# A dominant-bin gate over 16 images: bins decided on VectorE, one sigmoid per step, and TensorE's program as one loop

**Profiler page.** One profiled execution on the slowest core, in us unless ns is written; L12 is line 12 of the kernel. 1 busy time (PEld: TensorE's weight loads), 2 busy tenths in 40 slices (PEclk: granted clock), 3 DMA queues, 4 the chain that ended last, 5 costly groups with the idle time before them and its releaser, 6 DMA issues.

```text
span 3731.8 us, 185928 instructions
## 1 busy us (share of the span) xinstructions
PE 3176.9 (85%) x80944; PEld 2447.0 (66%) x80944; DVE 3320.4 (89%) x5169; ACT 3320.3 (89%) x2818; POOL 0.9 (0%) x5
## 2 busy tenths in 40 slices
PE   6879898998889889798898889889798997989855
PEld 6867676776767667676676667667676776767611
DVE  8989999999989889899898989999898998989833
ACT  6679998998989889898898989999898998989866
POOL 0000000000000000000000000000000000000000
PEclk9999999999999999999999999999999999999966
DMA  3368787887878778787787878878787787878787
GB/s 122 112 167 243 230 237 226 223 239 219 243 206 236 225 212 239 205 237 226 213 239 213 246 205 229 226 226 242 204 238 225 221 236 200 242 213 228 211 200 180
DMA packets 259542, 810.44 MB, mean 217 GB/s; under 512 B 29312, under 2 KB 29696, under 8 KB 226432
## 3 DMA queue, kind: packets, MB, share of 16 engines
q1 hardware_dynamic: 259200, 806.05, 76.9%
HBM read 537.50 MB, written 268.44 MB: 216 GB/s over the span
## 4 chain that ended last, share of the span: by engine, by line
PE 32%; DVE 25%; issue 25%; ACT 17%; ACTq 1%; DVEq 0%; DMA 0%; SPq 0%
PE counts L521 17%; DVE onehot_h L389 8%; PE pre L560 7%; PE logit L575 7%; DVE onehot_l L389 7%; ACT gate L284 6%; ACT att L333 4%; ACT hidden L292 3%; DVE high L467 2%; DVE x L406 2%; DVE att L490 2%; ACT raw L300 2%; PE diag L533 1%; DVE quanta L456 1%; DVE low L454 1%
## 5 line engine op out<-in xcount | busy, mean ns | idle before, releaser
L521 PEld LDWEIGHTS counts<-onehot_l,onehot_h 128*128 128x128 fp8e5 x65536 | 1977.5, 99 | 303.4 <-issue 296.1
L521 PE MATMUL counts<-onehot_l,onehot_h 128*128 128x64 fp8e5 x65536 | 2044.2, 194 | 126.7 <-issue 91.1
L389 DVE TENSOR_SCALAR onehot_h<-high 128x2048 uint16<-128x2048 uint16 x2048 | 1292.4, 683 | 55.3 <-issue 32.6
L406 DVE TENSOR_TENSOR x<-x,gate 128x1024 f32<-128x1024 f32 x512 | 624.1, 1219 | 315.1 <-ACT gate L284 309.9
L560 PE MATMUL pre<-att,w_part 64*64 64x512 bf16 x6144 | 480.8, 415 | 401.9 <-DVE att L490 271.0
L292 ACT ACTIVATE hidden<-pre,norm 128x1024 f32<-128x1024 f32 x512 | 664.3, 1297 | 164.4 <-PE pre L560 163.0
L284 ACT ACTIVATE gate<-logit,norm 128x1024 f32<-128x1024 f32 x512 | 665.1, 1299 | 29.9 <-PE logit L575 29.4
L389 DVE TENSOR_SCALAR onehot_l<-low 128x2048 uint16<-128x2048 uint16 x1024 | 658.0, 686 | 0.0
L575 PE MATMUL logit<-hidden,w 64*64 64x512 f32 x4096 | 591.2, 647 | 3.5 <-ACT gate L284 1.4
L333 ACT ACTIVATE att<-x,edge 128x2048 int16<-128x2048 f32 x256 | 538.6, 2104 | 0.0
L300 ACT ACTIVATE raw<-counts 128x512 f32<-128x512 f32 x512 | 352.2, 688 | 198.1 <-PE counts L521 184.3
(11 more groups left out here) (39 smaller groups left out, 365.4 us busy)
## 6 DMA issues: line engine op xcount, KB each, us to landing
x<-in_x SPq DMA_DIRECT2D x256, 1024.0 KB, 5.8
x<-in_x SPq DMA_DIRECT2D x512, 512.0 KB, 6.5
out_y<-x SPq DMA_DIRECT2D x1024, 256.0 KB, 4.2
keys<-in_keys SPq DMA_DIRECT2D x1, 256.0 KB, 2.7
sel<-in_sel SPq DMA_DIRECT2D x1, 128.0 KB, 2.5
pick<-in_pick SPq DMA_DIRECT2D x1, 65.0 KB, 1.9
ident<-in_ident SPq DMA_DIRECT2D x1, 64.0 KB, 1.9
w_rest<-in_w1t SPq DMA_DIRECT2D x1, 32.0 KB, 1.9
```

The costliest lines, as they stand in the source:

```text
L389: return V.tensor_scalar(dst, src.rearrange("p (t u) -> p t u", u=U), abs(by), mask, op, ALU.bitwise_and)
L406: V.tensor_tensor(cols, cols, gate[s][:, :], ALU.mult).then_inc(s_product, 1)
L521: last = T.matmul(counts[h][:, WN * g:WN * (g + 1)], oh[:, WM * at:WM * (at + 1)], ol[:, WN * at:WN * (at + 1)], start=t % PACK == 0, stop ...
```

**Timings so far.**

| what | value |
|---|---|
| time, median of three runs | 3723.3 us |
| time of the profiled execution | 3733.79 us |
| span of the profiled execution | 3731.8 us |
| granted TensorE clock, mean | 0.953 |
| PE busy | 3176.9 us (85%), 80944 instructions |
| PE weight loads busy | 2447.0 us (66%) |
| VectorE busy | 3320.4 us (89%) |
| ScalarE busy | 3320.3 us (89%) |
| DMA data queue, share of 16 engines | 76.9% |
| instruction queues q8 and q14 | 3.18 MB and 1.21 MB |
| chain that ended last | PE 32%, VectorE 25%, issue 25%, ScalarE 17% |
| att evictions by ScalarE between 1000 and 3000 us | 142 (one per step) |

**Reference program.**

```python
# x: (16, 64, 256, 256) f32; conv1_w 64x64, conv2_w 1x64, two batch norms with given mean and variance
flat = x.reshape(B * C, H * W)
in_range = (flat >= 0.0) & (flat <= 255.0)
idx = jnp.clip((flat * (256 / 255.0)).astype(jnp.int32), 0, 255)
hist = jnp.zeros((B * C, 256)).at[rows, idx].add(in_range)
dominant = hist.argmax(axis=-1).reshape(B, C)          # one bin per image and channel
att = (jnp.floor(x).astype(jnp.int32) != dominant[:, :, None, None])
a = relu(bn1(einsum('bchw,oc->bohw', att, conv1_w) + conv1_b))
a = sigmoid(bn2(einsum('bchw,oc->bohw', a, conv2_w) + conv2_b))   # one gate per pixel
return x * a                                            # spread over the 64 channels
```

**Patch.**

- TensorE runs one pair body for all images between the first and the last. The transpose of best and the matmul that spread the bins are gone from it.
- VectorE decides the bins in one chain: it turns best with its own transpose, reduces, extracts the bin and writes edge in four pieces of 32 partitions.
- conv2 writes its logits compactly: each half of a step has one used column of 32, and both halves accumulate into one 128 x 512 tile of PSUM (four blocks of 32 partitions, rows 0 and 1 in use).
- ScalarE takes one sigmoid of 128 x 512 per step, into slim.
- TensorE spreads slim over 64 partitions with constant weights (widen), four float32 matmuls for each half, into a gate tile in PSUM that VectorE's product reads.
- Lags: load, att and conv1 one step earlier, product one half later. Steps alternate between the channels' lower and upper half. diag and totals share a PSUM bank.

```diff
@@ -38,10 +38,11 @@
 L_HIST = 4
 L_LATE = 5
 L_TOTALS = 6
-L_LOAD2 = 21
-L_HALVES = 22
-L_CONV = 23
-L_OUT = 24
+L_LOAD2 = 20
+L_HALVES = 21
+L_CONV = 22
+L_OUT = 23
+L_LAST = 24
...
@@ -86,8 +87,8 @@
 class Pair:


-    def __init__(self, r, rep, image=None):
-        self.r, self.rep, self.image = r, rep, image
+    def __init__(self, r, rep):
+        self.r, self.rep = r, rep

...
@@ -104,24 +105,18 @@
     end = images * many
     for r in range(4):
         body(Pair(r, r))
-    with eng.Fori(4, many + 2) as r:
+    with eng.Fori(4, many + 3) as r:
         body(Pair(r, 4))
-    body(Pair(many + 2, many + 2, 1))
     body(Pair(many + 3, many + 3))
-    with eng.Fori(many + 4, 2 * many + 2) as r:
+    with eng.Fori(many + 4, end + 2) as r:
         body(Pair(r, many + 4))
-    if images > 2:
-        with eng.Fori(2, images) as n:
-            body(Pair(n * many + 2, 2 * many + 2, n))
-            with eng.Fori(3, many + 2) as r:
-                body(Pair(n * many + r, 2 * many + 3))
-    body(Pair(end + 2, end + 2, images))
+    body(Pair(end + 2, end + 2))
     with eng.Fori(end + 3, end + many + 3) as r:
         body(Pair(r, end + 3))
     body(Pair(end + many + 3, end + many + 3))


-def build(nc, x, w1t, w2r, par, ident_in, keys_in, pick_in, sel_in, gather_in, out, bin_scale):
+def build(nc, x, w1t, w2r, par, keys_in, sel_in, gather_in, widen_in, out, bin_scale):
     fp32, bf16, fp16 = mybir.dt.float32, mybir.dt.bfloat16, mybir.dt.float16
     fp8, u16, i16, i32 = mybir.dt.float8e5, mybir.dt.uint16, mybir.dt.int16, mybir.dt.int32
...
-        gate = [sb(f"gate{i}", [P, SUB], fp32) for i in range(2)]
-
-        ident = sb("ident", [P, P], fp32)
+        slim = [sb(f"slim{i}", [P, 512], fp32) for i in range(2)]
+
...
-        w2 = sb("w2", [P, C], fp32)
+        w2 = sb("w2", [P, 2, 32], fp32)
+        widen = sb("widen", [P, 2, C], fp32)
...
         counts = [pb(f"counts{i}", [P, HCOLS], fp32) for i in range(2)]
-        totals = pb("totals", [P, 512], fp32)
-        diag = pb("diag", [P, 512], fp32)
+        picked = pb("picked", [P, 512], fp32)
+        diag, totals = picked[:, 0:DCOLS], picked[:, DCOLS:2 * DCOLS]
         pre = pb("pre", [P, SUB], fp32)
-        logit = pb("logit", [P, SUB], fp32)
+        logit = pb("logit", [P, 512], fp32)
+        gate = pb("gate", [P, SUB], fp32)

...
@@ -276,13 +270,13 @@
                     hist, late, prep = oc.exists(j, L_HIST, n1), oc.exists(j, L_LATE, n1), oc.exists(j, L_PREP, n1)
                     conv, last = oc.exists(j, L_CONV, n1), oc.exists(j, L_OUT, n1)

-                    def sigmoid(s, lag):
-                        e = oc.count(j, lag)
-                        act.wait_ge(s_conv2, e * 2 + (s + 1))
-                        if oc.at_least(j, lag, 1):
-                            act.wait_ge(s_product, e * 2 + (s - 1))
-                        A.activation(gate[s][:, :], logit[:, :], ACT.Sigmoid,
-                                     scale=norm[:, 5:6], bias=norm[:, 1:2]).then_inc(s_gate, 1)
+                    def sigmoid():
+                        e = oc.count(j, L_OUT)
+                        act.wait_ge(s_conv2, e * 2 + 2)
+                        if oc.at_least(j, L_OUT, 2):
+                            act.wait_ge(s_gate, e * 2 - 2)
+                        A.activation(slim[(j - L_OUT) % 2][:, :], logit[:, :], ACT.Sigmoid,
+                                     scale=norm[:, 5:6], bias=norm[:, 1:2]).then_inc(s_slim, 1)

                     def relu(s):
                         e = oc.count(j, L_CONV)
...
@@ -312,7 +306,7 @@
                     if conv:
                         relu(0)
                     if last:
-                        sigmoid(1, L_OUT)
+                        sigmoid()
                     if prep:
                         if oc.at_least(j, L_PREP, 2):
                             act.wait_ge(s_onehots, ip - 1)
@@ -322,12 +316,11 @@
                         evict(0, L_HIST)
                     if conv:
                         relu(1)
-                        sigmoid(0, L_CONV)
                     if oc.exists(j, L_HALVES, n1):
                         e, k = oc.count(j, L_HALVES), buf2(j, L_HALVES)
                         act.wait_ge(x2_in[k], (oc.o + ((j - L_HALVES - k) // STEPS + 1)) * 32)
                         if oc.image is not None and j == L_HALVES % STEPS:
-                            act.wait_ge(s_edge, oc.image)
+                            act.wait_ge(s_edge, oc.image * (P // R))
                         if oc.at_least(j, L_HALVES, 2):
                             act.wait_ge(s_conv1, e * 2 - 2)
...
@@ -403,7 +393,7 @@
                         e, k = oc.count(j, lag), buf2(j, lag)
                         dve.wait_ge(s_gate, e * 2 + (s + 1))
                         cols = x2[k][:, SUB * s:SUB * (s + 1)]
-                        V.tensor_tensor(cols, cols, gate[s][:, :], ALU.mult).then_inc(s_product, 1)
+                        V.tensor_tensor(cols, cols, gate[:, :], ALU.mult).then_inc(s_product, 1)

                     def high_words(first, end):
...
@@ -433,20 +423,21 @@
                                 out=by_part(sums, a), in0=by_part(sums, a), scalar=unit, in1=by_part(keys, a),
                                 op0=ALU.mult, op1=ALU.add).then_inc(s_key, 1)
                         dve.wait_ge(s_key, oc.image * 2)
-                        if oc.rep > QUADS + 1:
-                            dve.wait_ge(s_bestT, oc.image - 1)
                         V.tensor_reduce(best[0:TROWS, :], sums[0:TROWS, :, :], axis=AX.X, op=ALU.max).then_inc(s_best, 1)
-                    if decide and j == 2:
-                        m2 = oc.image * 2 - 2
-                        dve.wait_ge(s_spread, oc.image)
-                        V.tensor_tensor(spread[:, :], bins, pick[:, P:P + SLOTS], ALU.mult)\
-                            .then_inc(s_edge2, 1)
-                        dve.wait_ge(s_edge2, m2 + 1)
-                        V.tensor_reduce(dom[:, :], spread[:, :], axis=AX.X, op=ALU.add).then_inc(s_edge2, 1)
-                        dve.wait_ge(s_edge2, m2 + 2)
+                        dve.wait_ge(s_best, oc.image)
+                        V.transpose(turned[:, :], best[:, :]).then_inc(s_turned, 1)
+                        dve.wait_ge(s_turned, oc.image)
+                        V.tensor_reduce(kmax[:, :], turned[:, :].rearrange("r (s m) -> r s m", s=SLOTS),
+                                        axis=AX.X, op=ALU.max).then_inc(s_kmax, 1)
+                        dve.wait_ge(s_kmax, oc.image)
+                        V.tensor_scalar(kbin[:, :], kmax[:, :], 255, 255, ALU.bitwise_and, ALU.bitwise_xor)\
+                            .then_inc(s_kbin, 1)
+                        dve.wait_ge(s_kbin, oc.image)
                         if oc.rep > QUADS + 1:
                             dve.wait_ge(s_halves, oc.image * ITEMS - ITEMS)
-                        V.tensor_scalar(edge[:, :], dom[:, :], -2.0, -0.5, ALU.mult, ALU.add).then_inc(s_edge, 1)
+                        for q in range(P // R):
+                            V.tensor_scalar(edge[R * q:R * (q + 1), :], kbin[:, q % 2:q % 2 + 1], -2.0, -0.5,
+                                            ALU.mult, ALU.add).then_inc(s_edge, 1)
                     if prep:
                         dve.wait_ge(s_quanta, ip + 1)
                         if oc.at_least(j, L_PREP, 2):
...
                         high_words(4, 6)
-                    if last:
-                        product(1, L_OUT)
+                    if oc.exists(j, L_LAST, n1):
+                        product(1, L_LAST)
                     if hot:
                         high_words(6, NH)
                     if prep:
@@ -466,20 +457,8 @@
                         dve.wait_ge(s_field, ip + 1)
                         V.tensor_tensor(high[bp][:, :], high[bp][:, :], quanta[:, :].bitcast(u16),
                                         ALU.logical_shift_left).then_inc(s_high, 1)
-                    if decide and j == 1:
-                        m4 = oc.image * 4 - 4
-                        dve.wait_ge(s_bestT, oc.image)
-                        V.tensor_reduce(kmax[:, :], turned[:, 0:TROWS].rearrange("r (s m) -> r s m", s=SLOTS),
-                                        axis=AX.X, op=ALU.max).then_inc(s_dec, 1)
-                        dve.wait_ge(s_dec, m4 + 1)
-                        V.tensor_copy(kint[:, :], kmax[:, :]).then_inc(s_dec, 1)
-                        dve.wait_ge(s_dec, m4 + 2)
-                        V.tensor_scalar(kbin[:, :], kint[:, :], 255, 255, ALU.bitwise_and, ALU.bitwise_xor)\
-                            .then_inc(s_dec, 1)
-                        dve.wait_ge(s_dec, m4 + 3)
-                        V.tensor_copy(kval[:, :], kbin[:, :]).then_inc(s_dec, 1)
-                    if conv:
-                        product(0, L_CONV)
+                    if last:
+                        product(0, L_OUT)
                     if hot:
                         dve.wait_ge(s_low, ih + 1)
...
```

(107 more changed lines are left out.)

**Outcome.** Run time went up by 1.4%.

The changed kernel takes 3776.24 us (median of 4 runs, 3771.91 to 3779.51), against 3721.22 us for the kernel before (median of 4). The ratio is 1.0144, 95% interval 1.0119 to 1.0169: 1.4% slower. The profiled execution has a span of 3777.7 us (before 3731.8 us), 45.9 us more; the medians differ by 55.0 us.

A forecast was written before the change was run, and what follows sets the result against it. VectorE was taken as the bound between image switches before, TensorE after the change. 3723 - 300 (switch stalls gone) + 220 (gates spread) = 3643 us, with loop entries about 3650 us, range 3575 to 3770.

The forecast's parts named there:

- One loop removes TensorE's stalls at image switches: TensorE at image switches: straight bodies' instructions must be brought in anew; one loop for all images has no such bodies.
- That is worth 300 us: TensorE's switch stalls: about 1.3 us per step, 20 us per image; 232 steps x 1.3 us = 300 us away.
- Spreading the gates gives back 220 us: TensorE's step: two added groups of 0.97 us put it 0.95 us above VectorE's 12.8; 232 x 0.95 = 220 us.
- TensorE becomes the bound: Each step: TensorE at 13.75 us replaces VectorE, at 12.8 us, as the bound.
- The rival in which the 32-row products don't overlap: TensorE's spread groups take 1.8 us or more, a step 15.3 us, kernel about 4010 us; slower overall had 0.16.
- stalls that stay in the one loop: Other way to a slower result: stalls remain in TensorE's one loop, kernel near 3800 us; no chance of its own.
- TensorE's step is 13.75 us: TensorE per step: about 11.7 us of own work plus 1.9 for spreading gives 13.6, with some hand-over 13.75 us.
- The bins' short operations, 2 us per image, fall into VectorE's slack: VectorE deciding the bins: about 2 us per image of short operations, absorbed by its new slack.
- A step averages 14.1 us before: Kernel before, 1000 to 3000 us: 142 steps of 14.1 us each, the basis for the switches' cost per step.
- ScalarE's lost sigmoids are off the path: ScalarE loses a full sigmoid and a half, about 1.6 us per step, but is then off the path.

**Why the prediction was wrong.**

The prediction was 3650 us, 2% faster; the kernel takes 3776 us and is 1.4% slower. The main cause: spreading the gates puts two float32 groups of 1.02 us into every step of TensorE, which had 11.7 us of work in a step of 12.8. TensorE's step is now 14.16 us long, above the 13.97 us that the kernel before averaged with all its stalls. With these two groups in bfloat16, 0.34 us each and nothing else changed, the kernel takes 3498.5 us; with the old gates put back it takes 3562.5 us.

- "One loop removes TensorE's stalls at image switches": right. Written-out bodies for the switches, put back into the changed kernel, cost 236 us and raise the instruction queue from 0.41 to 3.42 MB, and a run of like matmuls is broken off for 2.45 us in its middle.
- "That is worth 300 us" (1.3 us in each of 232 steps): too large when taken alone. One loop and the new decision of the bins, with the old gates, bring 167 us. In each image VectorE keeps a stop of about 2.4 us, likely for its own code, and 2.9 us for deciding the bins, and a step averages 13.27 us instead of 12.8. In the changed kernel that hardly shows, as TensorE is slower than VectorE anyway.
- "Spreading the gates gives back 220 us": it cost 214 us on top of that kernel, but this agreement is luck. TensorE's step is 0.41 us longer than predicted, and the step that it is counted from is 0.47 us longer too.
- "TensorE becomes the bound": right, 91% of the chain that ended last and 97.9 of 98 us busy. The rival in which the 32-row products don't overlap, with 1.8 us or more for a spread group and 4010 us in all, did not come: a spread group takes 1.02 us and a logit group 0.99 us, so its four products share the time as those of logit do. The measured 3776 us lies near the 3800 us forecast for "stalls that stay in the one loop", but not by that way: what is left of them on TensorE is one wait of 1.43 us per image.
- "TensorE's step is 13.75 us" (11.7 us of its own, 1.9 us for the spreading, 0.11 us for hand-overs): this is the step that failed. It measured 14.16 us, 0.41 us more, and 238 x 0.41 = 98 us of the missing 126. The distances that were added came from a kernel in which pre and logit had one tile shape. Now every group has another shape than its neighbour. From start to start, pre to logit grew from 0.68 to 0.77 us, logit to the next from 0.95 to 0.99, and the spread group took 1.02 instead of 0.97; twice in a step that is 0.36 us. Writing conv2's products with 32 columns in the kernel with the old gates, and nothing else, reproduces the 0.77 and the 0.99; why the spread group takes 1.02 us was not taken apart. Another 0.09 us per step comes from a wait that was not foreseen. There is one gate tile in PSUM, so the next spread waits until VectorE's product has read it. When VectorE decides the bins, its product comes late and TensorE stands still once per image. TensorE's timeline of the changed kernel at a switch shows it:

```profile
2242.06 1.22 DVE L396 TENSOR_TENSOR x<-x,gate 128x1024 f32<-128x1024 f32 x1
...
2243.38 1.09 PE L572 MATMUL gate<-slim,widen 32*64 32x512 f32 x8 [1.43 <-issue]
```

  The wait of 1.43 us is booked as "issue", but it ends 0.1 us after the product does. "The bins' short operations, 2 us per image, fall into VectorE's slack" was therefore not quite right: they take 2.9 us and hold TensorE up. Another 0.04 us is the return of the loop: from start to start, the counts group before the return takes 3.92 us instead of 3.84, once in a pair of steps. These parts are 0.49 us; less the 0.11 us allowed for hand-overs they give 0.38 of the 0.41 us.
- "A step averages 14.1 us before": this came from 1000 to 3000 us of the kernel before. That stretch has 143 of ScalarE's att instructions and not 142, but the first and the last of them are 142 steps apart, 14.07 us each, so 14.1 holds there. Over the whole middle it was 13.97 us, and (14.1 - 13.97) x 237 = 31 us of expected gain was never there. 98 + 31 is the miss, to within 3 us.
- "ScalarE's lost sigmoids are off the path": right. ScalarE's busy time fell by 335 us, it has 1% of the chain that ended last, and TensorE has no idle time in which to wait for it (97.9 of 98 us busy).

The forecast rested on the difference of two large terms, 300 us gained and 220 us lost. An error of 71 / 238 = 0.3 us in TensorE's step was enough to turn its sign.

**What to carry to other kernels.**

When work moves to an engine, compare its whole step afterwards with the average step of now, stalls included, and not with the undisturbed one; here 2.04 us moved onto an engine with 1.1 us to spare. A matmul that only copies values over partitions costs as much as a real one of the same type and columns, so give it the narrowest type that the result allows. On TensorE, keep repeated code in one loop body where a body of its own would be entered anew each time (17 us per image here), and put matmul groups of the same tile shape next to each other; take group lengths from rows in which the neighbours have the shapes of the new order.

**What the runs showed of the hardware.**

- ScalarE's recorded durations grow while it is never idle, and its pace doesn't. The timeline of ScalarE in the kernel before, on both sides of an idle time:

```profile
2124.53 1.56 ACT L292 ACTIVATE hidden<-pre,norm 128x1024 f32<-128x1024 f32 x1
2125.62 1.56 ACT L284 ACTIVATE gate<-logit,norm 128x1024 f32<-128x1024 f32 x1
...
2132.14 0.60 ACT L300 ACTIVATE raw<-counts 128x512 f32<-128x512 f32 x1 [1.10 <-issue]
...
2134.43 1.20 ACT L292 ACTIVATE hidden<-pre,norm 128x1024 f32<-128x1024 f32 x1
2135.52 1.20 ACT L284 ACTIVATE gate<-logit,norm 128x1024 f32<-128x1024 f32 x1
```

  The relu is recorded with 1.56 and 1.20 us, but the sigmoid starts 1.09 us after it both times. So the mean of hidden, 1297 ns before and 1201 ns after, is no faster instruction; count by starts.
- Four float32 products of 32 rows and 512 columns, each on another part of the array, took 1.02 us from start to start, and of bfloat16 0.34 us. Four float32 products of 64 rows (and 32 columns of weights instead of 64) took 0.99 us: half the rows did not make a group shorter.
- Reading the gate from PSUM instead of SBUF left the product's duration as it was, 1216 ns against 1218 ns.
